# VectorE makes both halves of a low part; its shifts and comparisons move behind q_lo in head 6, GpSimd's bias addition from head 4 to head 7

**Trace summary.** How to read it: one execution, slowest core, us unless ns; L and a number is a source line. 1 busy time by engine, 2 the same in 40 slices (tenths; PEclk the granted TensorE clock), 3 DMA queues, 4 the chain that set the end, 5 groups by cost and what they waited for, 6 DMA issues and landing times. The chain is left out here.

```text
span 978.1 us, 23567 instructions
## 1 busy us (share of the span) xinstructions
PE 890.3 (91%) x6288; PEld 820.3 (84%) x6288; DVE 711.0 (73%) x1846; ACT 655.8 (67%) x1699; POOL 693.3 (71%) x1045
## 2 busy tenths in 40 slices
PE   4899999999998999998989898989898958999985
PEld 3799999888887888897979797989798948899985
DVE  4766677778777878687868777777786638777765
ACT  5788787767776777676768675868686743265643
POOL 3886676867776777677767776777777765777566
PEclk9999999999999999999999999999999979999988
DMA  6666677534352524252524342434363437698792
GB/s 206 143 142 164 156 148 168 111 65 112 64 115 59 120 58 118 58 120 57 119 59 112 65 114 55 113 64 114 66 114 66 96 84 244 210 335 270 202 297 83
DMA packets 255700, 123.79 MB, mean 127 GB/s; under 512 B 213740, under 2 KB 235487, under 8 KB 255584
## 3 DMA queue, kind: packets, MB, share of 16 engines
q1 hardware_dynamic: 244864, 101.18, 44.8%
q0 software_dynamic: 8064, 21.25, 5.9%
q10 hardware_dynamic: 2656, 0.14, 0.2%
HBM read 39.87 MB, written 33.63 MB: 75 GB/s over the span
## 5 line engine op out<-in xcount | busy, mean ns | idle before, releaser
L515 POOL TENSOR_TENSOR pn<-prob,rinv 128x333 f32<-128x333 f32 x256 | 188.1, 758 | 168.6 <-DVE rinv L1075 167.7
L522 POOL TENSOR_TENSOR pl<-pn,ph 128x333 f16<-128x333 f32 x256 | 200.6, 806 | 0.0
L670 ACT ACTIVATE ph<-prob,rinv 128x333 f16<-128x333 f32 x256 | 134.5, 588 | 33.8 <-DVE rinv L1075 33.8
L676 ACT ACTIVATE prob<-ps_s,nmax 128x333 f32<-128x333 f32 x128 | 69.2, 541 | 118.1 <-DVE nmax L878 116.6
L1243 PE MATMUL ps_ar<-pth,v_hi 128*128 128x256 f16 (+1 forms) x384 | 106.6, 278 | 1.2 <-DVE o_lo L1038 1.2
L872 DVE SCALAR_TENSOR_TENSOR v_lo<-ps_g,vscale,v_hi 128x512 f16<-128x512 f32 (+1 forms) x96 | 71.7, 747 | 46.5 <-ACT v_hi L662 45.3
L1243 PE MATMUL ps_ar<-pth,v_lo 128*128 128x256 f16 (+1 forms) x384 | 104.8, 273 | 0.0
L1243 PE MATMUL ps_ar<-ptl,v_hi 128*128 128x256 f16 (+1 forms) x384 | 104.7, 273 | 0.0
L676 ACT ACTIVATE prob<-ps_g,nmax 128x333 f32<-128x333 f32 x128 | 69.0, 539 | 27.8 <-DVE nmax L878 26.7
L1243 PE MATMUL ps_s<-k_hi,q_hi 128*128 128x334 f32 x128 | 51.6, 403 | 37.8 <-DVE q_lo L864 37.3
L1243 PE MATMUL ps_k<-ln_hi,w_hi 128*128 128x334 f32 x256 | 82.3, 321 | 3.0 <-DVE ln_lo L1152 3.0
(11 more groups left out here) (391 smaller groups left out, 3235.8 us busy)
## 6 DMA issues: line engine op xcount, KB each, us to landing
xin<-by_first SPq DMA_DIRECT2D x32, 130.0 KB
xin<-by_second SPq DMA_DIRECT2D x14, 260.0 KB
x_all<-in_x_dram SPq DMA_DIRECT2D x7, 512.0 KB, 3.9
rows_turned<-x2t_hi SPq DMA_DIRECT2D x13, 256.0 KB, 2.4
rows_turned<-x2t_lo SPq DMA_DIRECT2D x13, 256.0 KB, 2.4
w_hi<-rows_turned SPq DMA_DIRECT2D x13, 256.0 KB, 3.1
w_lo<-rows_turned SPq DMA_DIRECT2D x13, 256.0 KB, 4.0
x_all<-by_first SPq DMA_DIRECT2D x12, 260.0 KB, 4.0
```

The costliest lines, as they stand in the source:

```text
L515: pool.tensor_tensor(pn[:, i, 0:KEYS], prob[:, h % 2, i, 0:KEYS], rinv[:, h % 2, i:i + 1].to_broadcast([P, KEYS]), ALU.mult).then_inc(norm ...
L522: pool.tensor_tensor(pl[:, h % 2, i, 0:KEYS], pn[:, i, 0:KEYS], ph[:, h % 2, i, 0:KEYS], ALU.subtract).then_inc(pl_ready, 1)
L670: act.activation(ph[:, par, i, 0:KEYS], prob[:, par, i, 0:KEYS], ACT.Identity, scale=rinv[:, par, i:i + 1]).then_inc(ph_ready, 1)
L676: act.activation(prob[:, h % 2, i, 0:KEYS], ps_s[i][:, 0:KEYS], ACT.Exp, bias=nmax[:, h % 2, i:i + 1], accum_out=rsum[:, i:i + 1]).then_in ...
```

**Old kernel.**

- median of 3 runs: 979.75 us (979.59 to 980.97)
- the profiled execution, its own time: 979.8 us
- its span, first to last instruction: 978.1 us
- mean granted clock of TensorE: 0.981
- busy: PE, DVE, ACT, POOL: 890.3, 711.0, 655.8, 693.3 us

**Task.**

```python
# x (16, 256, 256), ctx_1024 (16, 77, 256), float32
x = x + tanh(g_xattn[0]) * xattn(ctx_1024, layernorm(x), ...)
x = x + tanh(g_ffn[0]) * ffn(layernorm(x), ...)

def xattn(x, latents, ...):               # 8 heads of 128, 256 queries, 77 + 256 keys
    xn, ln = layernorm(x) * g + b, layernorm(latents) * g2 + b2
    q = ln @ Wq + bq
    k, v = split(concatenate([xn, ln]) @ Wkv + bkv)
    attn = softmax(q @ k.T * 128 ** -0.5) # per head
    return (attn @ v) @ Wo + bo

def ffn(x, ...):                          # 8 experts of width 128, 2 per token, and a shared one
    scores = sigmoid(x @ router_weight.T)
    # the better of two groups of four experts by scores + correction_bias, in it the best two
    return sum(w_e * down_e(silu(gate_e(x)) * up_e(x))) + shared(x)
```

**Modification.** Four things are moved or joined, and nothing else:

- `tokens_lo`: POOL's half is gone. DVE subtracts both halves in one instruction, 668 columns, where it made its half before, and raises the semaphore by two.
- `shifts2` and the comparison `is_gt` go from ahead of `rinv` in head 6 to behind `q_lo`, ahead of `is_equal`.
- The bias addition goes from the end of head 4 on POOL to the end of head 7.

```diff
@@ gpsimd
-            def tokens_lo(b, q):
-                pool.wait_ge(lnhi_ready, b + 1)
-                pool.tensor_tensor(ln_lo[:, q, 1, :], lnf[:, 1, :], ln_hi[:, q, 1, :].bitcast(F32), ALU.subtract).then_inc(lnlo_ready, 1)
-
...
-                if h == _when(b)["lo"] and _live(b + 1, BATCH):
-                    tokens_lo(b + 1, 1 - q)
...
-                if h == 4:
+                if h == 7:
                     rows = x_all[:, bass.ds(TT * b, TT), :]
                     pool.wait_ge(z_ready, 3 * (b + 1))
@@ vector
             def tokens_lo(b, q):
                 dve.wait_ge(lnhi_ready, b + 1)
-                dve.tensor_tensor(ln_lo[:, q, 0, :], lnf[:, 0, :], ln_hi[:, q, 0, :].bitcast(F32), ALU.subtract).then_inc(lnlo_ready, 1)
+                dve.tensor_tensor(ln_lo[:, q, :, :], lnf[:, :, :], ln_hi[:, q, :, :].bitcast(F32), ALU.subtract).then_inc(lnlo_ready, FC)
...
-                if h == 6 and first:
-                    shifts2(b)
-                if h == 6 and second:
-                    compare_all(b, ALU.is_gt, 0)
                 if h == 7 and second:
                     ranks(b)
...
+                if h == 6 and first:
+                    shifts2(b)
                 if h == 6 and second:
+                    compare_all(b, ALU.is_gt, 0)
                     compare_all(b, ALU.is_equal, EXP)
```

**Outcome.** New time over old: 0.9657, so faster.

The changed kernel takes 946.22 us (median of 4 runs, 943.02 to 948.44), the kernel before beside it 979.67 (977.9 to 980.97). The ratio is 0.9657, with a 95% interval of 0.9625 to 0.9689: 33.4 us less. The profiled execution took 945.7, its span is 943.9, and the granted clock has a mean of 0.987.

A forecast was written before the change was run, and what follows sets the result against it. PE, busy 91% of the span, was taken as the bound, so gains come from its waits. 11 batches x 2.25 = 24.75, plus 2.7, 1.3 and 1.5, gives 30.25; 979.8 - 30.25 = 949.5 us, range 942 to 961.

The forecast's parts named there:

- `ln_lo` is let in at the DMA's end: DVE, batch 9: the joined `ln_lo` waits only for the DMA (485.98) and ends at 486.72, 1.83 earlier.
- Both waits of PE in head 6 go: PE, batch 9: the waits of 2.44 for `q_lo` and 0.58 for `v_lo` both go, with 0.6 to spare.
- `copy_rows` ends earlier: POOL, batch 9: `copy_rows` ends at about 491.8 instead of 493.60.
- Comparisons held until 7.5 (493.4): DVE, head 6: `is_gt` held until 492.6, `is_equal` until 493.4; `v_lo` starts near 493.6, not at 495.87.
- From `v_lo` to the scores of head 0, 5.34: Batch 9: 5.34 from the start of `v_lo` puts the scores of head 0 at 498.95, 2.25 earlier.
- A new wait of 0.76 in head 7: PE, head 7: a new wait of 0.76 appears and takes back a quarter of the 3.02.
- The rest: Outside the 2.25 a batch: batch 14 gains 2.7, batch 15 1.3, batch 3's clock 1.5; batches 0 to 2 nothing.
- 1.5 for the clock: Head 7 of batch 3: clock granted at 0.50 for 3.40 us; 1.5 counted as gone with PE's wait.
- the forecast's 1.3: Batch 15: POOL is the end there, so only the 1.3 of the bias addition counts.
- C: Rival: the DMA does not hold `ln_lo`, which ends at 486.29; gain 34.1, time 945.7; chance 0.12.
- B: Rival: `ln_lo` waits behind two POOL instructions again, ending near 488.1; gain 21.5, time 958.3; chance 0.15.
- E: Rival: a DVE instruction waits out POOL's whole run; `v_lo` 0.45 later, about 982.5 us; chance 0.05.

The follow-up runs named there:

- `cmp_late`: Changed kernel with both comparisons moved behind the second row maximum of head 7 and the rank behind `q_lo` of head 7: 933.81 us, ratio 0.9539.
- `undo_whole`: Changed kernel with `ln_lo` in two halves again, POOL's half ahead of `pn` of head 5: 950.97 us, ratio 0.9714.
- `undo_bias`: Changed kernel with the bias addition back at the end of head 4 on POOL: 953.86 us, ratio 0.9744.
- `bias_behind_pn`: Changed kernel with the bias addition in head 5 on POOL, between `pn` and `pl`: 953.37 us, ratio 0.9740.
- `only_moves`: Kernel before with one edit, shift and `is_gt` behind `q_lo` in head 6: 960.03 us, ratio 0.9812.
- `gap_copy`: Changed kernel in which POOL's `pn` of head 6 waits for the semaphore `copy_rows` raises at its end: 935.96 us, ratio 0.9551.
- `only_whole`: Kernel before with one edit, DVE makes both halves of `ln_lo`: 978.96 us, ratio 0.9996.

**Why the prediction was right, step by step.**

The time lies 3.3 us below the forecast of 949.5 and inside the range. By its own steps, all on batch 9, counted from the scores of head 6 (485.90 before, 469.68 after):

- **`ln_lo` is let in at the DMA's end: right.** Forecast 1.28 long and ending 0.82 behind these scores; measured 1.35 and 0.87. The extra columns were sized at 0.35; the unheld instruction of batch 14 went from 0.50 to 0.85.
- **Both waits of PE in head 6 go: right**, and they were larger than the rows' idle time. The forecast took 2.44 + 0.58 = 3.02; head 6 became 3.53 shorter (9.17 to 5.64). The half microsecond more doesn't appear as idle time, because the rows count from modelled ends and matmuls overlap: unheld scores start 0.03 behind the start of the matmul ahead of them (477.32 to 477.35 in `cmp_late`), 0.24 before its modelled end, and behind a wait this overlap is lost.
- **`copy_rows` ends earlier: right.** Forecast 5.9 behind the scores of head 6, measured 5.91. The shift ends with it (5.93).
- **Comparisons held until 7.5 (493.4): right**, measured 7.50. The `v_lo` behind them was forecast at 7.70 and came at 7.43. This is the term that was mis-sized: from the row of before, where `v_lo` started 0.10 behind the comparison, I had left it two tenths behind; here it follows at once. 0.27 a batch, 3.0 us in 11.
- **From `v_lo` to the scores of head 0, 5.34: right**, 5.32. So the scores of head 0 come 12.75 behind those of head 6 (forecast 13.05), a gain of 2.56 a batch instead of 2.25.
- **A new wait of 0.76 in head 7: right in kind**, 0.78 in the row, and 1.03 by the kernel in which it is gone (7.11 against 6.08). It came in 10 batches, 4 to 13, and not in 11: head 7 of batch 3 took 6.21.
- **The rest.** By the starts of the scores, batches 3 to 13 became 29.2 shorter (forecast 24.75 and 1.5 for the clock). Batch 14 became 2.9 shorter (2.7). In batch 15 the scores of head 7 came 3.0 earlier, but the product behind them that waits for POOL's `w_lo` (796.94 before, 763.66 now) came only 1.4 earlier, counted from the scores of head 0 (746.57 and 714.70): POOL is the end there, and the forecast's 1.3 was right. Besides, the profiled execution lost 0.2 ahead of batch 3 and gained 0.9 behind this product, both forecast at nothing; no run here tells what from. Head 7 of batch 3 lost its dip.

**The rivals.** C's time, 945.7, is nearer to the result than the forecast's, but its mechanism isn't what the rows show: `ln_lo` isn't done at 0.85 but stands for half a microsecond until the DMA ends. The Trainium skill, page "SBUF — State Buffer", section "Who interferes with whom", would have had the issue of a DMA not hold it; the trace agrees only in batch 14, where `ln_lo` began 0.22 behind the DMA's start and took 0.85. In batches 3 to 13 it began 0.36 to 0.45 behind that start and took 1.35 to 1.42. B (held behind two instructions) and E (held behind the whole run) didn't come in this kernel. Their mechanism is not made up, though: the first comparison, let in at once in three of the experiments, stood behind a ready `pn` in the changed kernel.

The section "SBUF: two separate sides" of this page of the Trainium skill says that whichever instruction starts first gets the shared ports for the whole instruction. The "whole instruction" agrees with the shift's 1.05 and 0.75 beside neighbours of 1.03 and 0.73. "Starts first" doesn't carry as far: `ln_lo` stood from 473.64 on, the POOL instruction that began at 474.20 went ahead of it (`undo_whole`), and `pn` at 469.74 didn't (the changed kernel).

**What stays open.** When a POOL instruction ends and both the next one and a DVE instruction stand ready, either can be first. In one kernel it was the same one in ten batches of the loop out of ten; between kernels it changed, though the starts differ by hundredths of a microsecond alone. `ln_lo` lost at the bias addition and at POOL's half, and won at `pn`; the first comparison lost at `pn` in the changed kernel and in `undo_whole`, and won in `undo_bias`, `bias_behind_pn` and `only_moves`. What decides was not found, and no run looks at what in the chip does the holding. A gap of a quarter of a microsecond decides it for DVE, as `gap_copy` shows.

**What to carry to other kernels.**

Where a wait of the bounding engine goes back to a small instruction that takes many times its own work, look up what the neighbour engine runs in that time: two ways out worked here, to put the small instruction where the neighbour stands idle and to give the neighbour a short gap there. Price an edit by the chain that ends last after it, not by the wait that it removes: here three edits that took 2.2 us of POOL's work and two small instructions of DVE out of the way were worth 2.56 a batch together, and one of them alone nothing. Before moving an instruction, list who waits for its end as well as who waits for its output; the copy that was moved later had the next writer of its input behind it.

**What the hardware did that I had not expected.**

- A wait added to POOL (0.23) sped the changed kernel up by 10 us, since two DVE instructions took 0.48 in the gap where they had taken 1.65.
- A shorter head 6 was followed by more half-clock stretches in head 7: 9 of 12 batches with a wait of 2.43 at head 7 and none for `v_lo` in the rows before it (`only_whole`), against 2 of 12 with 2.44 and 0.58. By the estimate above they took back the whole gain of that edit.
- Idle time in the rows of PE understates what a wait costs: 3.02 of idle time were worth 3.53, and 0.78 were worth 1.03. About a quarter of a microsecond of overlap is lost at each wait.
